# New engine orders, other places for ScalarE's function tables, later key-mask loads and other VectorE forms in a four-layer transformer chain

## What was changed

All four orders and the counts of idle-filling matmuls are new. In ScalarE's order the `tab` items move: the one for Exp ahead of job 0 goes, the one for Gelu that stood ahead of job 2 now stands between the two jobs of the first attention, and the one for Gelu that stood ahead of `ex:9:0` now stands behind `ex:9:1`. The gates `u:ga:0` go ahead of the transposition of job 0's maxima, on TensorE and on VectorE; the key-mask preparation `u:kc` and the context statistics `l4:stat` go behind it. The two key-mask DMAs are issued after the second piece of WS (modulation weights) and gb (gate biases). The normalization of x becomes a tensor_scalar, that of the context stays as it was, and the division becomes a tensor_tensor.

```diff
 PE_ORDER
-u:m0:0 l0:t:0 l0:t:1 p0:qk:0 p0:v:1 p0:qk:1 s:0:0 s:0:1 p1:k:0 s:0:2 p0:v:0 s:0:3 s:1:0 s:1:1 st:0 tu:0 u:ga:0 s:1:2
-s:1:3 su:0 u:ga:1 tu:1 av:0:0 av:0:1 st:1 su:1 o0:y:0 u:m1:0 av:1:0 l1:t:0 av:1:1 p1:q:0 s:2:0 o0:y:1 s:2:1 s:2:3
+u:m0:0 l0:t:0 l0:t:1 p0:qk:0 p0:v:1 p0:qk:1 s:0:0 s:0:1 p0:v:0 p1:k:0 s:0:2 s:0:3 u:ga:0 s:1:1 tu:0 s:1:0 st:0 s:1:3
+s:1:2 su:0 u:ga:1 tu:1 av:0:0 av:0:1 st:1 su:1 o0:y:0 u:m1:0 av:1:0 l1:t:0 av:1:1 p1:q:0 s:2:0 o0:y:1 s:2:1 s:2:3
...
 DVE_ORDER
-u:c:0 l0:stat:0 u:m0:0 l0:xn:0 l0:stat:1 l0:xn:1 rope:0 u:k:0 rope:1 mx:0:0 mx:0:1 qm:1 mx:0:2 mx:0:3 qm:0 mx:1:0
-u:ci:0 u:kc:0 mx:1:1 l4:stat:0 l4:stat:1 tr:0 mx:1:2 u:ga:0 mx:1:3 u:ga:1 l4:xn:0 tr:1 nt:0:0 nt:0:1 o0:y:0 l1:stat:0
+l0:stat:0 l0:stat:1 u:c:0 l0:xn:0 l0:xn:1 u:m0:0 u:k:0 rope:0 rope:1 mx:0:0 mx:0:1 mx:0:2 mx:0:3 u:ci:0 mx:1:1 qm:0
+qm:1 u:ga:0 tr:0 mx:1:0 u:kc:0 mx:1:3 l4:stat:0 mx:1:2 u:ga:1 tr:1 l4:xn:0 l4:stat:1 nt:0:0 nt:0:1 o0:y:0 l1:stat:0
...
 ACT_ORDER
-l0:t:0 l0:t:1 p0:v:1 qb:0 qb:1 tab:exp p0:v:0 p1:k:0 ex:0:0 ex:0:1 ex:1:0 ex:1:1 l1:t:0 p1:q:0 tab:gelu l1:t:1 p1:q:1
-ex:2:0 p1:v:0 ex:2:1 ex:3:0 p1:v:1 ex:3:1 l2:t:0 m0:ha:0 m0:hb:0 l4:t:0 l4:t:1 l2:t:1 m0:ha:1 m0:hb:1 p2:k:0 l3:t:0
+l0:t:0 l0:t:1 p0:v:1 qb:0 p1:k:0 qb:1 p0:v:0 ex:0:0 ex:0:1 tab:gelu ex:1:0 tab:exp ex:1:1 l1:t:0 p1:q:0 l1:t:1 p1:v:0
+p1:q:1 ex:2:0 ex:2:1 ex:3:0 p1:v:1 ex:3:1 l2:t:0 m0:hb:0 m0:ha:0 l4:t:1 l4:t:0 l2:t:1 m0:hb:1 m0:ha:1 p2:k:0 l3:t:0
...
-tab:gelu ex:9:0 ex:9:1 x3:v:0 l7:t:0 m1:hb:0 m1:ha:0 l7:t:1 m1:ha:1 m1:hb:1 f:w1:0 l8:t:0 x3:v:1 x3:s:0 tab:exp l8:t:1
-x3:ev:0 x3:s:1 x3:h0:0 x3:h6:0 x3:h2:0 x3:h4:0 x3:lr:0 x3:ev:1 tab:silu x3:h0:1 x3:h4:1 x3:h2:1 x3:h6:1 x3:g:0 x3:lr:1
+ex:9:0 ex:9:1 tab:gelu x3:v:0 l7:t:0 m1:ha:0 m1:hb:0 l7:t:1 m1:hb:1 m1:ha:1 f:w1:0 l8:t:0 x3:v:1 x3:s:0 l8:t:1 x3:ev:0
+tab:exp x3:s:1 x3:h0:0 x3:h2:0 x3:h4:0 x3:h6:0 x3:ev:1 tab:silu x3:lr:0 x3:h0:1 x3:h4:1 x3:g:0 x3:h2:1 x3:lr:1 x3:h6:1
...
             sp.dma_start(ctxT[:], ctxT_in).then_inc(ctxT_ld, 16)
+            sp.dma_start(WS[:, S_CUTS[1]:, :], ws_in[:, S_CUTS[1]:, :]).then_inc(ws_ld[1], 16)
+            sp.dma_start(gb[:].rearrange("p g d -> p (g d)"), gb_in.partition_broadcast(128)).then_inc(gb_ld, 16)
             sp.dma_start(mc8[:], mc_in.partition_broadcast(128)).then_inc(key_ld, 16)
             sp.dma_start(mcT8[0:C, :], mcT_in).then_inc(key_ld, 16)
-            sp.dma_start(WS[:, S_CUTS[1]:, :], ws_in[:, S_CUTS[1]:, :]).then_inc(ws_ld[1], 16)
-            sp.dma_start(gb[:].rearrange("p g d -> p (g d)"), gb_in.partition_broadcast(128)).then_inc(gb_ld, 16)
...
-                v.scalar_tensor_tensor(out=(ctxs if k == 4 else xn)[0:t, s, :], in0=src[0:t, s, :], scalar=mv[0:t, o, s, 0:1],
-                                       in1=rs[0:t, o, s, 1:2].broadcast_to([t, D]), op0=ALU.subtract,
-                                       op1=ALU.mult).then_inc(done[s], 1)
+                if k == 4:
...
+                    return
+                v.tensor_scalar(xn[:, s, :], src[:, s, :], mv[:, o, s, 0:1], rs[:, o, s, 1:2],
+                                ALU.subtract, ALU.mult).then_inc(done[s], 1)
...
-                v.scalar_tensor_tensor(out=o, in0=vals, scalar=1.0, in1=r, op0=ALU.mult, op1=ALU.mult).then_inc(heads_out[s], 1)
+                v.tensor_tensor(o, vals, r, ALU.mult).then_inc(heads_out[s], 1)
```

More of the change, by code:

```diff
@@ L129 @@
 PE_ORDER = program("""
-u:m0:0 l0:t:0 l0:t:1 p0:qk:0 p0:v:1 p0:qk:1 s:0:0 s:0:1 p1:k:0 s:0:2 p0:v:0 s:0:3 s:1:0 s:1:1 st:0 tu:0 u:ga:0 s:1:2
-s:1:3 su:0 u:ga:1 tu:1 av:0:0 av:0:1 st:1 su:1 o0:y:0 u:m1:0 av:1:0 l1:t:0 av:1:1 p1:q:0 s:2:0 o0:y:1 s:2:1 s:2:3
-s:2:2 st:2 tu:2 l1:t:1 su:2 p1:q:1 p1:v:0 s:3:0 s:3:1 s:3:3 av:2:0 s:3:2 st:3 tu:3 av:2:1 su:3 p1:v:1 o1:y:0 av:3:0
-u:m2:0 av:3:1 l2:t:0 o1:y:1 m0:ha:0 m0:hb:0 l4:t:0 l4:t:1 l2:t:1 m0:y:0 m0:ha:1 m0:hb:1 p2:k:0 m0:y:1 l3:t:0 p2:v:0
-p2:q:0 s:4:1 u:ba:0 l3:t:1 s:4:0 s:4:2 p2:q:1 s:4:3 st:4 tu:4 s:5:1 s:5:0 su:4 p2:v:1 u:m3:0 s:5:2 s:5:3 av:4:0 av:4:1
@@ L135 @@
[L135 to L139, removed]
@@ L140 @@
-x3:ev:0 x3:h4:0 x3:s:1 x3:h0e:0 x3:h2e:0 x3:h6e:0 x3:lg:0 x3:h4e:0 x3:h4:1 x3:pt:1 x3:h2:1 x3:h0:1 x3:ev:1 x3:ee:0
-x3:h0e:1 x3:h6:1 x3:h4e:1 x3:h2e:1 x3:h6e:1 x3:lg:1 x3:g:0 x3:e:1 x3:ee:1 x3:g:1
+u:m0:0 l0:t:0 l0:t:1 p0:qk:0 p0:v:1 p0:qk:1 s:0:0 s:0:1 p0:v:0 p1:k:0 s:0:2 s:0:3 u:ga:0 s:1:1 tu:0 s:1:0 st:0 s:1:3
+s:1:2 su:0 u:ga:1 tu:1 av:0:0 av:0:1 st:1 su:1 o0:y:0 u:m1:0 av:1:0 l1:t:0 av:1:1 p1:q:0 s:2:0 o0:y:1 s:2:1 s:2:3
+s:2:2 st:2 tu:2 l1:t:1 p1:v:0 p1:q:1 su:2 s:3:0 s:3:1 s:3:3 av:2:0 s:3:2 st:3 tu:3 av:2:1 su:3 p1:v:1 o1:y:0 av:3:0
@@ new lines @@
+u:m2:0 av:3:1 l2:t:0 o1:y:1 m0:hb:0 m0:ha:0 l4:t:1 l4:t:0 l2:t:1 m0:y:0 m0:hb:1 m0:ha:1 p2:k:0 m0:y:1 l3:t:0 p2:v:0
+p2:q:0 s:4:1 u:ba:0 l3:t:1 s:4:0 s:4:2 p2:q:1 s:4:3 st:4 s:5:1 tu:4 s:5:0 p2:v:1 su:4 s:5:2 u:m3:0 s:5:3 av:4:0 av:4:1
+tu:5 st:5 su:5 o2:y:0 u:gb:0 av:5:0 av:5:1 p4:k:0 l5:t:0 o2:y:1 p3:qk:0 u:gb:1 p3:v:0 s:6:1 l5:t:1 s:6:2 s:6:0 p3:qk:1
+st:6 s:6:3 p3:v:1 p4:v:0 s:7:0 f:t0:0 tu:6 s:7:1 su:6 s:7:2 p4:v:1 s:7:3 av:6:0 tu:7 av:6:1 st:7 su:7 u:lgc:0 o3:y:0
+av:7:0 av:7:1 l6:t:0 o3:y:1 p4:q:0 s:8:0 f:w0:0 l6:t:1 s:8:3 x3:k:0 p4:q:1 s:8:1 s:8:2 st:8 s:9:2 tu:8 su:8 s:9:1
@@ L142 @@
+s:9:0 f:t1:0 s:9:3 av:8:0 tu:9 av:8:1 st:9 su:9 o4:y:0 u:bb:0 av:9:0 av:9:1 x3:v:0 l7:t:0 o4:y:1 m1:ha:0 m1:hb:0
+l7:t:1 m1:y:0 m1:hb:1 m1:ha:1 f:w1:0 m1:y:1 l8:t:0 x3:v:1 x3:s:0 x3:e:0 u:m4:0 x3:h0:0 x3:h2:0 l8:t:1 x3:pt:0 x3:h4:0
+x3:h6:0 x3:ev:0 x3:s:1 x3:lg:0 x3:h0e:0 x3:h4e:0 x3:h2e:0 x3:h6e:0 x3:pt:1 x3:h4:1 x3:ev:1 x3:h0:1 x3:h2:1 x3:h4e:1
+x3:ee:0 x3:h0e:1 x3:h2e:1 x3:g:0 x3:lg:1 x3:e:1 x3:h6:1 x3:h6e:1 x3:ee:1 x3:g:1
 """)
 DVE_ORDER = program("""
-u:c:0 l0:stat:0 u:m0:0 l0:xn:0 l0:stat:1 l0:xn:1 rope:0 u:k:0 rope:1 mx:0:0 mx:0:1 qm:1 mx:0:2 mx:0:3 qm:0 mx:1:0
@@ L151 @@
-mx:6:1 mx:6:0 mx:6:2 qm:7 mx:6:3 tr:6 mx:7:0 mx:7:1 mx:7:2 mx:7:3 nt:6:0 tr:7 nt:6:1 u:lgc:0 o3:y:0 l6:stat:0 nt:7:0
-l6:xn:0 nt:7:1 o3:y:1 l6:stat:1 qm:8 l6:xn:1 mx:8:0 mx:8:3 mx:8:1 mx:8:2 mx:9:2 tr:8 qm:9 mx:9:1 mx:9:0 mx:9:3 nt:8:0
+l0:stat:0 l0:stat:1 u:c:0 l0:xn:0 l0:xn:1 u:m0:0 u:k:0 rope:0 rope:1 mx:0:0 mx:0:1 mx:0:2 mx:0:3 u:ci:0 mx:1:1 qm:0
+qm:1 u:ga:0 tr:0 mx:1:0 u:kc:0 mx:1:3 l4:stat:0 mx:1:2 u:ga:1 tr:1 l4:xn:0 l4:stat:1 nt:0:0 nt:0:1 o0:y:0 l1:stat:0
+u:lp:0 u:m1:0 l1:xn:0 nt:1:0 nt:1:1 qm:2 mx:2:0 o0:y:1 mx:2:1 l1:stat:1 mx:2:3 mx:2:2 l1:xn:1 tr:2 qm:3 mx:3:0 mx:3:1
@@ new lines @@
+mx:3:3 l4:xn:1 mx:3:2 nt:2:0 tr:3 nt:2:1 o1:y:0 l2:stat:0 nt:3:0 u:m2:0 l2:xn:0 nt:3:1 o1:y:1 l2:stat:1 l2:xn:1 m0:y:0
+l3:stat:0 l3:xn:0 m0:y:1 l3:stat:1 qm:4 l3:xn:1 mx:4:1 u:ba:0 mx:4:0 mx:4:2 mx:4:3 qm:5 mx:5:1 tr:4 mx:5:0 mx:5:2
+u:m3:0 mx:5:3 nt:4:0 tr:5 nt:4:1 o2:y:0 l5:stat:0 u:gb:0 nt:5:0 l5:xn:0 nt:5:1 o2:y:1 l5:stat:1 qm:6 u:gb:1 l5:xn:1
+mx:6:1 mx:6:0 mx:6:2 qm:7 mx:6:3 mx:7:0 tr:6 mx:7:1 mx:7:2 mx:7:3 nt:6:0 tr:7 nt:6:1 u:lgc:0 o3:y:0 l6:stat:0 nt:7:0
+l6:xn:0 nt:7:1 o3:y:1 l6:stat:1 qm:8 l6:xn:1 mx:8:0 mx:8:3 mx:8:1 mx:8:2 tr:8 mx:9:2 qm:9 mx:9:1 mx:9:0 mx:9:3 nt:8:0
@@ L153 @@
 tr:9 nt:8:1 o4:y:0 l7:stat:0 u:bb:0 nt:9:0 l7:xn:0 nt:9:1 o4:y:1 l7:stat:1 l7:xn:1 m1:y:0 l8:stat:0 l8:xn:0 m1:y:1
-l8:stat:1 x3:s:0 l8:xn:1 x3:px:0 u:m4:0 x3:pt:0 x3:s:1 x3:px:1 x3:lg:0 x3:pt:1 x3:r2:0 x3:e:0 x3:lg:1 x3:r2:1 x3:y:0
+l8:stat:1 x3:s:0 x3:px:0 l8:xn:1 u:m4:0 x3:pt:0 x3:s:1 x3:lg:0 x3:px:1 x3:pt:1 x3:r2:0 x3:e:0 x3:lg:1 x3:r2:1 x3:y:0
 x3:e:1 x3:y:1
@@ L158 @@
 ACT_ORDER = program("""
-l0:t:0 l0:t:1 p0:v:1 qb:0 qb:1 tab:exp p0:v:0 p1:k:0 ex:0:0 ex:0:1 ex:1:0 ex:1:1 l1:t:0 p1:q:0 tab:gelu l1:t:1 p1:q:1
-ex:2:0 p1:v:0 ex:2:1 ex:3:0 p1:v:1 ex:3:1 l2:t:0 m0:ha:0 m0:hb:0 l4:t:0 l4:t:1 l2:t:1 m0:ha:1 m0:hb:1 p2:k:0 l3:t:0
-p2:v:0 p2:q:0 l3:t:1 p2:q:1 ex:4:0 p2:v:1 ex:4:1 ex:5:0 ex:5:1 tab:exp p4:k:0 l5:t:0 p3:qk:0 p3:v:0 l5:t:1 p3:qk:1
+l0:t:0 l0:t:1 p0:v:1 qb:0 p1:k:0 qb:1 p0:v:0 ex:0:0 ex:0:1 tab:gelu ex:1:0 tab:exp ex:1:1 l1:t:0 p1:q:0 l1:t:1 p1:v:0
+p1:q:1 ex:2:0 ex:2:1 ex:3:0 p1:v:1 ex:3:1 l2:t:0 m0:hb:0 m0:ha:0 l4:t:1 l4:t:0 l2:t:1 m0:hb:1 m0:ha:1 p2:k:0 l3:t:0
+p2:q:0 p2:v:0 l3:t:1 p2:q:1 ex:4:0 p2:v:1 ex:4:1 ex:5:0 tab:exp ex:5:1 p4:k:0 l5:t:0 p3:qk:0 p3:v:0 l5:t:1 p3:qk:1
 p3:v:1 p4:v:0 f:t0:0 ex:6:0 p4:v:1 ex:6:1 ex:7:0 ex:7:1 l6:t:0 p4:q:0 f:w0:0 l6:t:1 x3:k:0 p4:q:1 ex:8:0 f:t1:0 ex:8:1
-tab:gelu ex:9:0 ex:9:1 x3:v:0 l7:t:0 m1:hb:0 m1:ha:0 l7:t:1 m1:ha:1 m1:hb:1 f:w1:0 l8:t:0 x3:v:1 x3:s:0 tab:exp l8:t:1
-x3:ev:0 x3:s:1 x3:h0:0 x3:h6:0 x3:h2:0 x3:h4:0 x3:lr:0 x3:ev:1 tab:silu x3:h0:1 x3:h4:1 x3:h2:1 x3:h6:1 x3:g:0 x3:lr:1
+ex:9:0 ex:9:1 tab:gelu x3:v:0 l7:t:0 m1:ha:0 m1:hb:0 l7:t:1 m1:hb:1 m1:ha:1 f:w1:0 l8:t:0 x3:v:1 x3:s:0 l8:t:1 x3:ev:0
+tab:exp x3:s:1 x3:h0:0 x3:h2:0 x3:h4:0 x3:h6:0 x3:ev:1 tab:silu x3:lr:0 x3:h0:1 x3:h4:1 x3:g:0 x3:h2:1 x3:lr:1 x3:h6:1
 x3:g:1
@@ L168 @@
 POOL_ORDER = program("""
[L169 to L172, removed]
+l0:r:0 z:0 l0:r:1 z:1 kb:0 kb:1 z:2 l4:r:0 gw:0:0 gw:0:1 z:3 kx:1:0 z:4 gw:2:1 l1:r:0 tb:1 br:0:0 kx:1:1 gw:1:0 br:1:0
```

(17 more changed lines are left out.)

## The program it belongs to

```python
# L0: self-attention with rope, cross-attention to ctx, MLP, each gated
x = x + g_msa * (attn(rope(qkv(ln(x)*(1+sc)+sh)), mask) @ attn_out_W)
x = x + g_x * (attn(ln(x)*(1+sc_x)+sh_x, ctx, key_mask) @ co_W)
x = x + g_mlp * (gelu(xm @ mlp_W1 + b1) @ mlp_W2 + b2)
# L1: x + cross-attention(ada_ln(x, cond), ada_ln(ctx, cond)) @ Wp + bp
# L2: gated self-attention, cross-attention to ctx, gated gelu MLP
# L3: attention to ctx gives the evidence; a softmax router mixes 3 experts
nx = layer_norm(x) * gamma + beta
evidence = softmax(nx @ Wq @ (ctx @ Wk).T / sqrt(128)) @ (ctx @ Wv)
h = silu(concat(nx, evidence, cond) @ e_w1 + e_b1)
routed = sum((h @ e_w2 + e_b2) * softmax(router_logits))
g = sigmoid(silu(combined @ gate_w1 + gate_b1) @ gate_w2 + gate_b2)
return x + g * (routed @ out_w + out_b)
```

## Baseline

| what | value |
|---|---|
| time, median of 3 runs | 139.06 us (138.97 to 139.77) |
| the profiled execution, its time and its span on the slowest core | 138.28 us, 136.5 us |
| busy: TensorE, VectorE, ScalarE, GpSimd | 121.9, 86.3, 63.7, 42.1 us |
| idle-filling matmuls among TensorE's | 106, 31.7 us |
| table loads of ScalarE | 11, mean 1283 ns |
| normalization xn, SCALAR_TENSOR_TENSOR 128x128 | 16, mean 367 ns |
| division avm, SCALAR_TENSOR_TENSOR 128x64 | 20, mean 320 ns |
| expert mix, TENSOR_SCALAR and SCALAR_TENSOR_TENSOR 128x128 from PSUM | mean 348 and 352 ns |
| chain that ended last: TensorE, VectorE, ScalarE, issue | 50%, 20%, 11%, 11% |

### One profiled run, no edit

The page is one execution under the profiler, slowest core; times in us unless marked ns, Lnnn a source line. Parts: engine busy times, 40 slices in busy tenths (PEclk is TensorE's granted clock), DMA queues, the critical chain, the costliest instruction groups (busy, mean ns, idle before and its releaser), DMA issues.

```text
span 136.5 us, 3093 instructions; the slowest of 8 cores (134.0 to 136.5 us)
## 1 busy us (share of the span) xinstructions
PE 121.9 (89%) x1122; PEld 75.1 (55%) x1122; DVE 86.3 (63%) x285; ACT 63.7 (47%) x127; POOL 42.1 (31%) x93
## 2 busy tenths in 40 slices
PE   7868998999969989889999999899998989799990
PEld 2435344464423745764755455455443778798990
DVE  0246999878553683349477877779776734524563
ACT  3021603256190655536634247334498555538330
POOL 3413893941100095152002759215004121100000
PEclk9999999999995999999999999999999999959999
DMA  4869999910000000000000000000000000000001
GB/s 93 189 132 307 334 367 317 285 51 8 0 0 0 5 2 0 2 0 5 0 5 0 2 0 0 5 0 0 5 0 5 0 0 0 0 5 0 0 0 41
DMA packets 2928, 7.39 MB, mean 54 GB/s; under 512 B 916, under 2 KB 1889, under 8 KB 2530
## 3 DMA queue, kind: packets, MB, share of 16 engines
q1 hardware_dynamic: 2626, 6.74, 16.2%
q10 hardware_dynamic: 288, 0.46, 1.4%
HBM read 7.07 MB, written 0.13 MB: 53 GB/s over the span
## 4 chain that ended last, share of the span: by engine, by line
PE 50%; DVE 20%; issue 11%; ACT 11%; DMA 4%; POOL 2%; SPq 0%; ACTq 0%; DVEq 0%; POOLq 0%
PE score L1204 8%; PE misc L1045 6%; ACT P L586 5%; PE big L1013 5%; DVE mhl L785 4%; DMA WS<-in_ws 4%; PE misc L926 3%; PE score L988 3%; PE big L1111 3%; PE misc L1067 2%; PE big L1032 2%; PE misc L1154 2%; PE misc L936 2%; PE misc L961 2%; DVE xn L746 2%
## 5 line engine op out<-in xcount | busy, mean ns | idle before, releaser
L1204 PE MATMUL score<-oneb 128*128 128x512 bf16 x106 | 31.7, 396 | 1.2 <-POOL oneb L502 1.0
L438 POOL TENSOR_TENSOR rs<-rs,mhalf 128x1 f32<-128x1 f32 (+1 forms) x18 | 9.9, 551 | 59.5 <-DVE rs L740 59.5
L785 DVE TENSOR_REDUCE mhl<-score 128x4 bf16<-128x308 f32 (+1 forms) x40 | 21.4, 558 | 3.9 <-PE score L988 3.6
L586 ACT ACTIVATE P<-big 128x1024 f32<-128x1024 f32 (+1 forms) x16 | 15.8, 1019 | 17.3 <-PE big L1032 17.3
L545 ACT ACTIVATE hT<-misc,tab 128x128 f32<-128x128 f32 x16 | 7.3, 458 | 17.8 <-PE misc L936 17.8
L1045 PE MATMUL misc<-P,Vp 77*32 77x128 f32 (+1 forms) x320 | 12.9, 285 | 3.0 <-ACT P L586 1.4
L1204 PEld LDWEIGHTS score<-oneb 128*128 128x128 bf16 x106 | 10.2, 105 | 9.4 <-issue 3.5
L1045 PEld LDWEIGHTS misc<-P,Vp 77*32 77x32 f32 (+1 forms) x320 | 8.0, 111 | 7.1 <-ACT P L586 5.8
L815 DVE TENSOR_TENSOR xs<-xs,misc 128x128 f32<-128x128 f32 x14 | 4.0, 287 | 11.4 <-PE misc L926 6.3
L476 POOL TENSOR_TENSOR GW<-W,G 128x128 f32<-128x128 f32 (+1 forms) x10 | 7.8, 785 | 1.2 <-DVE G L709 1.2
L797 DVE STREAM_TRANSPOSE avt<-misc 128x128 f32<-128x128 f32 x20 | 6.2, 312 | 3.0 <-PE misc L1045 2.6
(11 more groups left out here) (178 smaller groups left out, 239.1 us busy)
## 6 DMA issues: line engine op xcount, KB each, us to landing
WS<-in_ws SPq DMA_DIRECT2D x1, 1536.0 KB, 13.8
W<-in_w SPq DMA_DIRECT2D x1, 1472.0 KB, 18.8
W<-in_w SPq DMA_DIRECT2D x1, 1152.0 KB, 15.8
W<-in_w SPq DMA_DIRECT2D x1, 768.0 KB, 14.1
W<-in_w ACTq DMA_DIRECT2D x1, 320.0 KB, 6.6
W<-in_w SPq DMA_DIRECT2D x1, 320.0 KB, 6.7
gb<-in_gb SPq DMA_DIRECT2D x1, 320.0 KB, 14.3
xb<-in_xb SPq DMA_DIRECT2D x1, 320.0 KB, 12.5
```

The lines of the kernel that those rows point to most:

```text
L438: g.tensor_tensor(rs[0:t, o, s, 1:2], rs[0:t, o, s, 0:1], mhalf[0:t], ALU.pow).then_inc(rstd[s], 1)
L586: nc.scalar.activation(P[s][0:kw, 8 * half:8 * half + 8, :].rearrange("p (g h) q -> p g (h q)", g=4), big[0:kw, :, 2 * half * T:2 * (half ...
L785: v.tensor_reduce(mhl[:, s, 32 * g:32 * g + 4], at(item)[:, 0:4 * kw].rearrange("p (h k) -> p h k", h=4), AX, ALU.max).then_inc(free(item), 1)
L1204: mm(score[:, turn % NB, :].rearrange("p (h k) -> p h k", h=8), oneb[:], oneb[:, 0:64].unsqueeze(1).broadcast_to([128, 8, 64]), start=True ...
```

## A guess before measuring

The prediction took one chain through all engines as the bound, with table loads counting only where the chain waits for ScalarE. It summed 139.1 - 1.1 - 1.4 + 0.5 - 1.0 to about 136.1 us, range 133.6 to 138.6 us.

## Timing with the edit

| what | before | after |
|---|---|---|
| time, median (range) | 139.01 us (138.8 to 139.77, 4 runs) | 133.07 us (132.65 to 134.9, 4 runs) |
| profiled execution: its time, its span, all cores | 138.28 us, 136.5 us, 134.0 to 136.5 us | 132.65 us, 130.7 us, 129.4 to 130.7 us |
| mean granted clock of TensorE, lowest and highest core | 0.975 to 0.987 | 0.987 to 1.000 |
| table loads of ScalarE | 11 | 9 |

Executions more than 1.5% above the fastest of their kernel, or with one die over 1% behind the other at a lower clock, are left out of the ratios, here the one of 134.9 us.

What follows compares the result with a forecast made beforehand.

Steps and rivals of the forecast that it cites:

- TensorE would stand at the gates until the weights WS land: At the start: gates wait for WS, at 18.3 us before, perhaps 0.9 us earlier now; job 0's subtraction ends near 23.3 us.
- the new forms of normalization and division: VectorE's normalization and division, 367 and 320 ns: little gain by the nearest forms, an estimated 1 us off along the chain.
- the loads between jobs 8 and 9: Gelu and Exp loads there go; job 9 still waits for its scores, so 1.4 of 2.8 us is counted as gain.
- The load ahead of job 2: Job 2's first exponential waits behind a Gelu load after its subtraction; removing the load takes off about 1.1 us.
- The start: Up to job 0's subtraction: VectorE gets ahead but TensorE waits at the gates; 0.5 us added, 23.3 instead of 22.8.
- The expected lead of VectorE: At the start, VectorE reaches job 0's transposed maxima some 2 us earlier, without key mask and context statistics ahead.
- The pair of loads between jobs 0 and 1: The new Gelu entry brings two loads of 1.28 us where ScalarE idles 3.17 us; they should cost nothing.
- nine loads in all: ScalarE's table loads over the whole kernel: nine left of eleven, not seven, by the new order.
- The way to a slower kernel: WS no earlier, start loses 1.5 us; pair before job 1 costs 2.6: 140.7 us; chance 0.09 of over 1% slower.

## Review

### Why the prediction was right or wrong

The direction was right and the time was not: 136.1 us was forecast with a range of 133.6 to 138.6, and the kernel takes 133.07 us where it took 139.01. The main cause, about half of the 5.9 us, is that two Gelu table loads left the path, the one ahead of job 2 and the one between jobs 8 and 9 (with the Exp load behind it). With these two entries moved and nothing else the time was 135.1 and 135.69 us (ratio 0.978, interval 0.959 to 0.997), some 3 us less. With all table entries put back into the new kernel it was 137.69 us in one execution, in a series in which the kernel before took 137.9 to 138.98; an Exp load ahead of job 0 is back on the path there too, so that this loss is not theirs alone. The two loads cost in two ways, as waits and through TensorE's clock, and the prediction counted only the first.

Three steps failed: that TensorE would stand at the gates until the weights WS land, that the new forms of normalization and division would give 1.0 us, and that TensorE's clock and the orders of the later jobs were put at nothing. The second, and the loads between jobs 8 and 9, were counted some 2 us too high together and stood in for part of what was left out; that the forecast missed by only some 3 us is in part luck.

- **The load ahead of job 2, counted 1.1 us as a wait:** near in size and short of a consequence. With the two entries moved alone, jobs 0 to 2 took 14.71 us instead of 16.13, 1.4 us less. But behind the load TensorE was idle for 1.13 us, and then its granted clock on six of the eight cores was 0.57 to 0.74 between 41 and 45 us, on the slowest core (0.57) most of that stretch at 1.2 GHz; on core 0 sixteen products took 1.08 us instead of 0.64. No core of the kernel before passed 0.987 in mean. Seven more idle-filling matmuls in it, four there and three in the last layer, all eleven loads kept, brought all cores to 0.997 or more and the time to 136.76 us (ratio 0.983, interval 0.975 to 0.991). The Trainium skill ("TensorE: Matmul & The Clock Gate", section "What's actually happening") says that the clock depends on how busy TensorE has lately been; the two clock figures of core 0, 0.61 behind the idle time and 1.00 with it filled, agree. The forecast had no term for it.
- **The loads between jobs 8 and 9, counted 1.4 of 2.8 us:** too much. The distance fell from 3.83 to 3.06 us with the entries moved alone, so 0.8 us; the scores that job 9 waits for took up the rest (2.04 us of waiting). In the new kernel the stretch from job 8 to job 9 is 0.5 us shorter.
- **The start, counted as a loss of 0.5 us:** the step that failed is that TensorE would stand at the gates until WS lands at about 17.4 us. That was the slowest core's 13.8 us of transfer with a small lead. WS landed at 14.9 to 18.9 us on the eight cores before and at 14.5 to 15.3 after; on core 4 the transfer took 11.6 us in both kernels and was issued 1.61 us earlier, and the gates ran at 15.35 us with no wait. The expected lead of VectorE came: job 0's maxima were copied at 19.34 us instead of 22.05. Job 0's exponentials came 1.24 us earlier there, a gain and not a loss; on the slowest core they came at 22.92 us instead of 22.83, as its clock fell early. With the new start alone the time did not move (138.23 us, ratio 0.997), since every core still fell in clock. On cores at full clock it took a further 1.7 us off the kernel that had the loads moved (133.1 to 131.4 us), some of which is the spread of job 0's start from core to core (21.99 to 23.69 us before).
- **The new forms of normalization and division, counted 1.0 us:** nothing of it in the operations. On core 4 their medians were 352 and 226 ns before and 344 and 225 ns after. They were not run by themselves.
- **TensorE's clock in the last layer, not counted:** on the slowest core before the stretch from job 9 to the end took 33.17 us, and 32.40 on a core with the idle time filled. Three cores before fell there, behind 0.71 us in which TensorE waits for a softmax. With the two loads moved two of eight cores still fell there, with the new start as well five; the kernel after shows no such idle time and no such fall. The new order of the last layer was not run by itself.
- **The other orders, not counted:** about 2.0 us on cores at full clock (131.4 us with the start and the loads moved, 129.4 after). Of this 0.95 us lies between job 3 and the first MLP, 6.90 us before and 5.95 after: there a division of VectorE took 1.25 us beside GpSimd's multiply of 1.26 us, and takes 0.22 us after. Moving that multiply alone made another operation of VectorE wait instead (1.32 in place of 0.34 us) and left the time at 134.83 us. A further 0.9 us between jobs 4 and 8 and about 1.0 behind job 9, against some losses between, were not separated by a run and stay open.
- **The pair of loads between jobs 0 and 1, counted as free, and nine loads in all:** right. The pair leaves 0.22 us of idle time on the slowest core and 0.34 on core 4, and job 0 to job 1 takes 4.96 us with it and 4.97 with all entries put back, where it is gone (core 7 in both). The way to a slower kernel, that WS would land no earlier and this pair would not fit, did not come about.

The stretches between the starts of the exponentials show where the time went, in us; job 0's start differs by up to 1.7 us from core to core, so cores are compared by stretches and not by spans:

| stretch | before, slowest core | before, the two entries moved, core at 0.999 | before, idle time filled, core at 1.000 | after, slowest core |
|---|---|---|---|---|
| start to job 0 | 22.83 | 23.42 | 23.00 | 22.92 |
| job 0 to 2 | 16.13 | 14.71 | 16.12 | 14.98 |
| job 2 to 4 | 26.26 | 24.81 | 24.79 | 24.18 |
| job 4 to 8 | 32.88 | 32.87 | 32.87 | 32.00 |
| job 8 to 9 | 5.23 | 4.46 | 5.22 | 4.76 |
| job 9 to the end | 33.17 | 32.73 | 32.40 | 31.86 |
| span | 136.5 | 133.0 | 134.4 | 130.7 |

On the slowest core 5.8 us went. The two loads' part is the 1.15 us from job 0 to 2, the 0.47 from job 8 to 9, and of the 2.08 from job 2 to 4 the 1.47 that the lower clock cost (26.26 against 24.79): 3.1 us, about as much as moving the two entries alone gave. The clock in the last layer is 0.8 us. The other orders are the remaining 2.0, and the start on this core is 0.1 lost.

### What to carry to other kernels

Here a table load on the path was priced twice: by what waited for it, and by what TensorE's clock did after the idle time behind it; look at the granted clock by stretches before pricing a wait at its own length. A gain ahead of such a place may not reach the end until the place itself is mended, so test parts of a change together as well as alone. When a transfer decides whether an engine waits, read its landing on several cores, not on the slowest alone. When entries are put back to test a cause, see that none of them lands on the path where it was not before.
